# Last feed-forward of an audio tower: ranges taken with the scaling, rounding on ScalarE, clips in bf16 on VectorE, wider gelu, down projection by halves of the tokens

## The chip, the core and the metric

One core of a Trainium2 chip runs the kernel. The core has TensorE for matmuls, VectorE and ScalarE for elementwise work, GpSimd for the rest, and SyncE, whose queue issues the transfers here. The metric is the device time of one execution in microseconds; a profiled execution also gives its span, from the first to the last instruction.

## What is computed

960 tokens (64 sequences of 15) of 256 features pass two layers: attention, a mixture of experts, a second attention and, last, a feed-forward with simulated 8-bit quantisation. Only this last part matters here. `x` is the layer norm of `h`, (960, 256); `W1` is (1024, 256), `W2` is (256, 1024).

```python
def _affine_quantize(x):
    amin, amax = (jnp.min(x), jnp.max(x))
    scale = jnp.maximum((amax - amin) / 255.0, 1e-08)
    zp = jnp.clip(jnp.round(-amin / scale) + QMIN, QMIN, QMAX)
    q = jnp.clip(jnp.round(x / scale) + zp, QMIN, QMAX)
    return (q, scale, zp)

def _qlinear(x, W, b):
    xq, sx, zx = _affine_quantize(x)
    wq, sw = _sym_quantize(W)
    acc = jnp.einsum('bsh,oh->bso', xq - zx, wq)
    return acc * (sx * sw) + b

h = _qlinear(x, W1, b1)
h = jax.nn.gelu(h, approximate=False)
out = _qlinear(h, W2, b2)
```

`QMIN, QMAX` are -128 and 127. The minimum and maximum go over a whole tensor, so that no element can be quantised before the last one is known, once for `x` and once for the 1024 hidden rows. The result is added to `h`.

## The kernel before

It is written engine by engine: each engine has its own list of instructions in program order, and semaphores (`wait_ge`, `then_inc`) tie the lists together. No scheduler moves anything. Activations lie transposed, features on the 128 partitions and tokens along the columns, in two halves of 480 tokens (`NC = 2`, `TC = 480`); a feature block of 128 is a "row" here: 2 for `h` and `x` (`DK`), 8 for the hidden layer (`HM`).

The last feed-forward runs thus. `ln_dve_center` to `ln_dve_scale` do the layer norm; the multiply at L302 writes `hn_dense`. L1422 and L1423 take maximum and minimum of each half. L1450 merges them, GpSimd's `partition_all_reduce` (L1570) does so over the partitions, and `levels` (L1439 to L1446, one column each) makes scale and bounds. L1456 scales on VectorE and rounds by adding the constant `MAGIC`, L1459 clips, both in fp32 in `x_m`; ScalarE's L1035 takes `MAGIC` off again and writes `x_q` in bf16. TensorE multiplies with the quantised weights (L803), first all eight rows of the first half, then those of the second, one PSUM bank of 480 columns at a time; ScalarE applies the gelu bank by bank (L1040) into `hid1`. VectorE takes maximum and minimum of two rows of one half at a time (L1464, L1465). A second all-reduce (L1572) and second levels follow, then for each of the eight rows, both halves together, VectorE's L1474 and L1478 and ScalarE's L1044, which writes `hid_q`. The down projection (L811) goes row by row, and within a row over both halves, so that all four results end with the last row. VectorE adds each result times its scale to `h` (L1486), and SyncE sends out a half of the tokens at a time (L407), 480 KB each. GpSimd adds the bias to `h` beforehand (L1568). On VectorE the waits stand in program order, so that an instruction that waits holds up all those behind it.

## Time and profile before

| | us |
|---|---|
| median of 3 runs | 658.05 |
| lowest and highest | 657.71, 661.8 |
| profiled execution | 662.74 |
| its span | 659.8 |

| engine | busy us | share of the span |
|---|---|---|
| TensorE | 586.7 | 89% |
| VectorE | 331.4 | 50% |
| ScalarE | 243.8 | 37% |
| GpSimd | 98.9 | 15% |

The page gives the busy share over the span in 40 slices; the last two slices of the span are those of the final transfers. Over most of the span TensorE is the engine that works without pause; the last 54 us read differently, and the tables by stage and the timelines are the views for them. A timeline row gives the start, the time from the start of the first to the end of the last of its instructions, the engine and the line; "x2" is the number of instructions merged into the row, and the bracket says how long the engine had been idle and who released it.

### The profile page before, as it was taken

How to read it: one execution, taken by the hardware profiler on the slowest of the kernel's cores; microseconds unless marked ns; L12 is line 12 of the kernel's file. 1: busy time of each engine (PE TensorE's matmuls, PEld its weight loads, DVE VectorE, ACT ScalarE, POOL GpSimd, SP SyncE). 2: the span in 40 equal slices, each digit the busy share in tenths (PEclk: the TensorE clock that was granted, in tenths of full speed). 3: DMA queues.
4: the chain of work that ended last, by engine and by line, in shares of the span. 5: the costliest groups of instructions: out<-in, count | busy, mean ns of one | idle time of the engine just before them, and what ended most of it. 6: DMA issues, size and time to landing. Idle time of an engine off the chain costs nothing.

```text
span 659.8 us, 10435 instructions
## 1 busy us (share of the span) xinstructions
PE 586.7 (89%) x3854; PEld 385.4 (58%) x3855; DVE 331.4 (50%) x524; ACT 243.8 (37%) x383; POOL 98.9 (15%) x78
## 2 busy tenths in 40 slices
PE   9999999999999998978999999999989984689405
PEld 5766666667667565778455455554547754566202
DVE  1345443444644444345344334444216689865796
ACT  0344444444444443230234333344321263464424
POOL 0111011111112111001022221122130004503000
PEclk9999999999999998987999999999988996599667
DMA  9112224041313310020210100001008000000001
GB/s 311 57 48 121 72 112 169 14 183 32 151 40 143 137 45 16 14 61 16 81 33 32 32 26 21 32 32 32 25 21 250 1 1 1 1 2 1 0 0 60
DMA packets 11407, 40.02 MB, mean 61 GB/s; under 512 B 2041, under 2 KB 5809, under 8 KB 10105
## 3 DMA queue, kind: packets, MB, share of 16 engines
q1 hardware_dynamic: 9561, 34.73, 15.0%
q0 software_dynamic: 1824, 4.98, 2.4%
q8 instruction: 16, 0.26, 0.2%
q14 instruction: 6, 0.05, 0.0%
HBM read 35.25 MB, written 4.46 MB: 60 GB/s over the span
## 4 chain that ended last, share of the span: by engine, by line
PE 42%; issue 39%; DVE 9%; POOL 4%; DMA 3%; ACT 2%; POOLq 0%; SPq 0%; DVEq 0%; ACTq 0%
PE ps L595 12%; PE ps L628 8%; PE ps L273 3%; POOL arena L1504 3%; PE ps L613 2%; PE ps L422 2%; PE ps L698 2%; DVE experts L1328 1%; PE ps L257 1%; DMA arena<-ys 1%; PE ps L504 1%; PE ps L746 1%; PE ps L265 1%; DMA arena<-hs,row_in 1%; PE ps L588 1%
## 5 line engine op out<-in xcount | busy, mean ns | idle before, releaser
L595 PE MATMUL ps<-experts,arena 128*64 x304 | 97.0, 462 | 1.2 <-ACT arena L915 1.2
L598 PE MATMUL ps<-arena 128*64 128x352 f32 x304 | 97.0, 462 | 0.0
L447 PE MATMUL ps<-hn,arena 128*128 128x480 f32 x192 | 83.3, 576 | 1.7 <-ACT arena L835 0.7
L1080 DVE TENSOR_TENSOR arena<-ps,arena 120x480 f32<-120x480 f32 x32 | 21.0, 657 | 91.1 <-PE ps L457 90.5
L595 PEld LDWEIGHTS ps<-experts,arena 128*64 128x64 f32 x304 | 40.0, 137 | 42.0 <-issue 24.4
L628 PE MATMUL ps<-experts,arena 128*64 x228 | 54.8, 392 | 5.4 <-issue 2.5
L1504 POOL TENSOR_TENSOR arena<-arena,stat 120x960 f32<-120x960 f32 x16 | 28.8, 1798 | 196.8 <-DVE stat L1094 196.8
L447 PEld LDWEIGHTS ps<-hn,arena 128*128 128x128 f32 x192 | 34.1, 190 | 40.2 <-issue 25.8
L504 PE MATMUL ps<-arena 128*128 128x480 f32 x128 | 56.1, 583 | 1.0 <-ACT arena L874 0.7
L630 PE MATMUL ps<-hn,arena 128*64 128x256 f32 x228 | 54.9, 392 | 0.0
L273 PE MATMUL ps<-mean_w 128*128 128x128 f32 x318 | 49.8, 322 | 1.1 <-DVE eps L1049 1.1
L273 PEld LDWEIGHTS ps<-mean_w 128*128 128x128 f32 x318 | 47.2, 234 | 3.6 <-issue 2.8
L927 ACT ACTIVATE arena<-ps 128x352 f32<-128x352 f32 x38 | 17.6, 464 | 81.3 <-PE ps L598 81.3
L628 PEld LDWEIGHTS ps<-experts,arena 128*64 128x64 f32 x228 | 30.5, 140 | 23.6 <-issue 11.2
L1250 DVE COPY arena<-experts 128x1408 f32 x38 | 33.7, 888 | 15.2 <-issue 9.2
L598 PEld LDWEIGHTS ps<-arena 128*64 128x64 f32 x304 | 40.0, 137 | 0.0
L853 ACT ACTIVATE arena<-arena 120x960 f32<-120x960 f32 x16 | 16.1, 1004 | 63.7 <-DVE arena L1087 63.6
L1520 POOL DMA_INDIRECT ys<-arena,row_out x19 | 18.8, 987 | 138.0 <-DVE arena L1243 138.0
L504 PEld LDWEIGHTS ps<-arena 128*128 128x128 f32 x128 | 23.7, 195 | 22.9 <-issue 22.0
L490 PEld LDWEIGHTS ps<-arena 128*128 128x128 f32 x256 | 31.0, 192 | 6.4 <-issue 6.4
L1243 DVE TENSOR_SCALAR arena<-ps,slot_gate 128x256 f32<-128x256 f32 x19 | 9.2, 483 | 46.0 <-PE ps L630 46.0
L457 PE MATMUL ps<-arena 128*120 128x120 f32 x256 | 30.9, 273 | 0.7 <-ACT arena L840 0.7
(210 smaller groups left out, 994.0 us busy)
## 6 DMA issues: line engine op xcount, KB each, us to landing
experts<-experts_dram SPq DMA_DIRECT2D x8, 2176.0 KB, 8.6
arena<-w_qkv_dram SPq DMA_DIRECT2D x8, 512.0 KB, 3.6
arena<-w_out_dram SPq DMA_DIRECT2D x8, 256.0 KB, 2.6
arena<-ys SPq DMA_DIRECT2D x4, 480.0 KB, 6.8
experts<-w_up_dram SPq DMA_DIRECT2D x1, 1024.0 KB, 10.6
experts<-w_down_dram SPq DMA_DIRECT2D x1, 1024.0 KB, 12.4
arena<-x_patches_dram SPq DMA_DIRECT2D x2, 480.0 KB, 4.9
arena<-x_patches_dram SPq DMA_DIRECT2D x1, 960.0 KB, 7.4
```

The lines of the kernel that those rows point to most:

```text
L273: pe.matmul(bank(b, P), mean_w[:, :], mean_w[:, :], start=True, stop=True)
L447: mm = pe.matmul(bank(banks[n]), w_qkv[:, k, col:col + P], hn[:, k, c * GC:(c + 1) * GC, 0:GRP], start=(k == 0), stop=(k == DK - 1))
L457: mm = pe.matmul(ps[0:2 * GRP, 2 + b, g * 120:(g + 1) * 120], qT[:, c * GC + 4 * b + g, :, :].rearrange("p h q -> p (h q)"), kB[:, 4 * b + ...
L490: mm = pe.matmul(ps[:, 6 + b, g * 120:(g + 1) * 120], vB[:, c * GC + 4 * b + g, :], pT[:, 4 * b + g, :], start=True, stop=True)
L504: mm = pe.matmul(bank(m if last else 4 + m), w_out[:, k, m * P:(m + 1) * P], oT[:, k, c * TC:(c + 1) * TC], start=(k == 0), stop=(k == 1))
L595: pe.matmul(ps[0:HALF, j, 0:FH], x_T[:, b, k, 0:HALF], experts[:, e, k * 2 * F + j * FH:k * 2 * F + (j + 1) * FH], start=(k == 0), stop=(k ...
L598: mm = pe.matmul(ps[HALF:P, j, 0:FH], x_T[:, b, k, HALF:P], up_b[:, k, j * FH:(j + 1) * FH], start=(k == 0), stop=(k == DK - 1))
L628: pe.matmul(ps[0:HALF, 6, 0:D], hid_T[:, b, f, 0:HALF], experts[:, e, W2_AT + f * D:W2_AT + (f + 1) * D], start=(f == 0), stop=(f == 5))
L630: mm = pe.matmul(ps[HALF:P, 6, 0:D], hid_T[:, b, f, HALF:P], down_b[:, f * D:(f + 1) * D], start=(f == 0), stop=(f == 5))
L1080: dve.tensor_tensor(sc[0:120, c, 4 * b:4 * b + 4, :, 0:GRP], ps[0:120, 2 + b, 0:TC].rearrange("p (g r k) -> p g r k", g=4, r=2), mask0[0:1 ...
L1250: dve.tensor_copy(up_b[:, :, part * F:(part + 1) * F], experts[:, e, 0:DK * 2 * F].rearrange("p (k n) -> p k n", k=DK) [:, :, part * F:(pa ...
L1504: pool.tensor_tensor(part, part, stat0[0:120, c, 2, :].unsqueeze(2).broadcast_to([120, 2 * GC, GRP]), ALU.mult).then_inc(prob_set, 1)
```

## The change

Five edits, all in the last feed-forward:

- **Ranges with the scaling.** The multiply of the layer norm becomes `tensor_tensor_reduce`, which also gives the maximum; the minimum is a reduce per row of 480 columns.
- **Rounding by ScalarE.** Scaling and adding `MAGIC` move from VectorE to ScalarE, which starts when the third instruction of `levels` (semaphores `x_inv`, `hid_inv`) is done. `levels` is written anew, with the final factor in it, and again has nine instructions.
- **Bounds in bf16 by VectorE.** VectorE takes `MAGIC` off and applies the lower bound (bf16 out), then the upper bound (bf16 in and out). The hidden rows go in eight pairs of rows of one half, first half first.
- **Wider gelu.** The up projection goes row by row, both halves behind each other in neighbouring banks, and one ScalarE instruction of 960 columns does the gelu of both. The hidden ranges go over 1, 2, 2, 2 and 1 rows.
- **Down projection by halves.** All rows of the first half, then all of the second. ScalarE scales the first half's result and GpSimd adds `h`; VectorE does the second half as before. Each of the four results has its own transfer of 240 KB.

```diff
             for c in range(NC):
-                sp.wait_ge(final, c + 1)
-                sp.dma_start(out[:, :, c * TC:(c + 1) * TC], out_sb[:, :, c * TC:(c + 1) * TC]).then_inc(out_done, 16)
+                for m in range(DK):
+                    sp.wait_ge(final[c], m + 1)
+                    sp.dma_start(out[:, m, c * TC:(c + 1) * TC], out_sb[:, m, c * TC:(c + 1) * TC]).then_inc(out_done, 16)
...
-            for n in range(NC * HM):
-                c, m = n // HM, n % HM
-                if m == 0:
-                    pe.wait_ge(x_q_set, c + 1)
-                if n >= 8:
-                    pe.wait_ge(hid1_set, n - 7)
-                for k in range(DK):
-                    mm = pe.matmul(bank(n % 8), w_up_q[:, k, m * P:(m + 1) * P], x_q[:, k, c * TC:(c + 1) * TC],
-                                   start=(k == 0), stop=(k == DK - 1))
+            for m in range(HM):
+                for c in range(NC):
+                    if m == 0:
+                        pe.wait_ge(x_q_set, c + 1)
+                    if m >= 4 and c == 0:
+                        pe.wait_ge(hid1_set, m - 3)
+                    for k in range(DK):
+                        mm = pe.matmul(bank(2 * (m % 4) + c), w_up_q[:, k, m * P:(m + 1) * P],
+                                       x_q[:, k, c * TC:(c + 1) * TC], start=(k == 0), stop=(k == DK - 1))
                 mm.then_inc(up1_done, 1)
-            pe.wait_ge(hid1_set, HM * NC)
-            for k in range(HM):
-                pe.wait_ge(hid_q_set, k + 1)
-                for c in range(NC):
+            pe.wait_ge(hid1_set, HM)
+            for c in range(NC):
+                for k in range(HM):
+                    if k % 2 == 0:
+                        pe.wait_ge(hid_q_set, c * HM // 2 + k // 2 + 1)
                     for m in range(DK):
...
+            act.wait_ge(x_inv, 1)
             for c in range(NC):
-                act.wait_ge(x_rounded, c + 1)
-                act.activation(x_q[:, :, c * TC:(c + 1) * TC], x_m[:, :, c * TC:(c + 1) * TC], ACT.Copy,
-                               bias=-MAGIC).then_inc(x_q_set, 1)
...
+                act.activation(x_m[:, :, c * TC:(c + 1) * TC], hn_dense[:, :, c * TC:(c + 1) * TC], ACT.Copy,
+                               bias=MAGIC, scale=q_stat[:, 28:29]).then_inc(x_rounded, 1)
+            for m in range(HM):
+                act.wait_ge(up1_done, m + 1)
+                act.activation(hid1[:, m, :].rearrange("p (c t) -> p c t", c=NC),
+                               ps[:, 2 * (m % 4):2 * (m % 4) + 2, 0:TC], ACT.Gelu, bias=b_up[:, m:m + 1],
                                scale=q_stat[:, 20:21]).then_inc(hid1_set, 1)
-            for m in range(HM):
-                act.wait_ge(hid_rounded, m + 1)
-                act.activation(hid_q[:, m, :], hid1[:, m, :], ACT.Copy, bias=-MAGIC).then_inc(hid_q_set, 1)
+            act.wait_ge(hid_inv, 1)
+            for n in range(HM):
+                c, m = n // 4, n % 4 * 2
+                part = hid1[:, m:m + 2, c * TC:(c + 1) * TC]
+                act.activation(part, part, ACT.Copy, bias=MAGIC, scale=q_stat[:, 52:53]).then_inc(hid_rounded, 1)
+            for m in range(DK):
+                act.wait_ge(down1_done, m + 1)
+                if m == 0:
+                    act.wait_ge(hid_step, LEVEL_STEPS)
+                act.activation(out_sb[:, m, 0:TC], bank(m), ACT.Copy, scale=q_stat[:, 21:22]).then_inc(out_scaled, 1)
...
-                ln_dve_scale(dve, 3, c)
-                dve.wait_ge(hn_set, 6 + c + 1)
-                part = hn_dense[:, :, c * TC:(c + 1) * TC]
-                dve.tensor_reduce(q_stat[:, 12 + c:13 + c], part, AX.XY, ALU.max).then_inc(x_range, 1)
-                dve.tensor_reduce(q_stat[:, 14 + c:15 + c], part, AX.XY, ALU.min, negate=True).then_inc(x_range, 1)
...
+                dve.wait_ge(ln_spread, 6 + c + 1)
+                for k in range(DK):
+                    n = 2 * c + k
+                    dve.tensor_tensor_reduce(hn_dense[:, k, c * TC:(c + 1) * TC], ln_xc[:, c, k, :], bank(6 + c),
+                                             1.0, -3e38, ALU.mult, ALU.max,
+                                             accum_out=q_stat[:, 12 + n:13 + n]).then_inc(hn_set, 1)
+                for k in range(DK):
+                    n = 2 * c + k
+                    dve.wait_ge(hn_set, 6 + n + 1)
+                    dve.tensor_reduce(q_stat[:, 16 + n:17 + n], hn_dense[:, k, c * TC:(c + 1) * TC], AX.X, ALU.min,
+                                      negate=True).then_inc(x_range, 1)
...
+            def clip_low(n):
+                c, m = n // 4, n % 4 * 2
+                dve.wait_ge(hid_rounded, n + 1)
+                dve.tensor_scalar(hid_q[:, m:m + 2, c * TC:(c + 1) * TC], hid1[:, m:m + 2, c * TC:(c + 1) * TC],
+                                  MAGIC, q_stat[:, 54:55], ALU.subtract, ALU.max).then_inc(hid_clipped, 1)
+
+            def clip_high(n):
+                c, m = n // 4, n % 4 * 2
+                part = hid_q[:, m:m + 2, c * TC:(c + 1) * TC]
+                dve.wait_ge(hid_clipped, n + 1)
+                dve.tensor_scalar(part, part, q_stat[:, 55:56], None, ALU.min).then_inc(hid_q_set, 1)
+
             for n in range(HM):
...
+                clip_low(n)
+                if n > 0:
+                    clip_high(n - 1)
+            clip_high(HM - 1)
...
+            for m in range(DK):
+                pool.wait_ge(out_scaled, m + 1)
+                part = out_sb[:, m, 0:TC]
+                pool.tensor_tensor(part, part, h[:, m, 0:TC], ALU.add).then_inc(final[0], 1)
```

The lines of the changed kernel are a few higher than those of the kernel before. Three places of the program's order, each before and after; a row is a line, its operation, what it writes and reads, and the semaphores it waits for. In the names, `experts` is the large buffer in which the last feed-forward's tensors lie, `hn` the layer norm's output, `arena` the centred input, `ps` PSUM.

VectorE, layer norm and ranges of one half of the tokens, before:

```order
L293 RECIPROCAL rstd<-rstd 120x4 [waits ln_sd_set]
L302 TENSOR_TENSOR hn<-arena,ps 128x480 [waits ln_spread]
L302 TENSOR_TENSOR hn<-arena,ps 128x480
L1422 TENSOR_REDUCE experts<-hn 128x1 [waits hn_set]
L1423 TENSOR_REDUCE experts<-hn 128x1
```

and after:

```order
L298 RECIPROCAL rstd<-rstd 120x4 [waits ln_sd_set]
L1436 ISA hn,experts<-arena,ps 128x480 [waits ln_spread]
L1436 ISA experts 128x1
L1436 ISA hn,experts<-arena,ps 128x480
L1436 ISA experts 128x1
L1442 TENSOR_REDUCE experts<-hn 128x1 [waits hn_set] x2
```

Each multiply has become two instructions, the second of which writes the accumulated column; the reduce for the maximum is gone, and that for the minimum is split in two.

VectorE, the end of the second `levels` and the first hidden rows, before:

```order
L1445 TENSOR_SCALAR experts<-experts 128x1 [waits hid_step]
L1446 TENSOR_SCALAR experts<-experts 128x1 [waits hid_step]
L1471 TENSOR_TENSOR experts<-experts 128x1 [waits hid_step]
L1474 TENSOR_SCALAR experts<-experts 128x960 x2
L1478 TENSOR_SCALAR experts<-experts 128x960 [waits hid_step]
```

and after:

```order
L1466 TENSOR_SCALAR experts<-experts 128x1 [waits hid_step]
L1467 TENSOR_SCALAR experts<-experts 128x1 [waits hid_step]
L1468 TENSOR_TENSOR experts<-experts 128x1 [waits hid_step]
L1497 TENSOR_SCALAR experts<-experts 128x2x480 [waits hid_rounded,hid_step]
L1497 TENSOR_SCALAR experts<-experts 128x2x480 [waits hid_rounded]
L1504 TENSOR_SCALAR experts<-experts 128x2x480 [waits hid_clipped]
```

The first of the two wide instructions now waits for ScalarE; the lower clip of a pair of rows stands ahead of the upper clip of the pair before it.

ScalarE, from the load of the gelu table to its end, before:

```order
L336 ACT_TABLE_LOAD
L336 ACTIVATE probe<-eps 1x1
L1035 ACTIVATE experts<-experts 128x2x480 [waits x_rounded] x2
L1040 ACTIVATE experts<-ps,arena,experts 128x480 [waits up1_done] x16
L1044 ACTIVATE experts<-experts 128x960 [waits hid_rounded] x8
```

and after:

```order
L341 ACT_TABLE_LOAD
L341 ACTIVATE probe<-eps 1x1
L1042 ACTIVATE experts<-hn,experts 128x2x480 [waits x_inv]
L1042 ACTIVATE experts<-hn,experts 128x2x480
L1046 ACTIVATE experts<-ps,arena,experts 128x960 [waits up1_done] x8
L1053 ACTIVATE experts<-experts 128x2x480 [waits hid_inv]
L1053 ACTIVATE experts<-experts 128x2x480 x7
L1058 ACTIVATE experts<-ps,experts 128x480 [waits hid_step,down1_done]
L1058 ACTIVATE experts<-ps,experts 128x480 [waits down1_done]
```

ScalarE's copies wait for the levels instead of VectorE's clips, the gelus are half as many and twice as wide, and two instructions on the down projection's result are new at its end.

## Rows read from the trace of the kernel before

**Rows 1.** Table by stage; "(x)" counts instructions, then TensorE's granted clock, transfers.

```profile
core 0: us, PE busy (x) PEld busy (x) DVE busy (x) ACT busy (x) POOL busy (x), PEclk, DMA share, GB/s
...
619.30:622.00 2.70, 2.68 (x7) 1.01 (x8) 0.35 (x2) 2.37 (x4) 0.00 (x0) 0.50 0.00 0
622.00:627.40 5.40, 5.29 (x26) 2.35 (x24) 5.40 (x6) 5.40 (x9) 0.00 (x0) 1.00 0.00 0
627.40:639.00 11.60, 0.00 (x0) 0.00 (x0) 11.58 (x11) 3.61 (x6) 0.00 (x0) 0.71 0.00 0
...
644.50:649.30 4.80, 4.76 (x13) 1.71 (x13) 4.80 (x9) 3.64 (x4) 0.00 (x0) 0.50 0.00 0
649.30:654.40 5.10, 4.61 (x21) 1.65 (x19) 3.39 (x6) 3.27 (x4) 0.00 (x0) 0.99 0.00 0
654.40:659.80 5.40, 0.00 (x0) 0.00 (x0) 1.86 (x3) 0.00 (x0) 0.00 (x0) 0.67 0.48 182
```

**Rows 2.** Timeline of VectorE, layer norm, ranges and levels of the input.

```profile
605.97 1.22 DVE L302 TENSOR_TENSOR hn<-arena,ps 128x480 f32<-128x480 f32 x2 [1.41 <-PE ps L281]
607.22 1.15 DVE L1422 TENSOR_REDUCE experts<-hn 128x1 f32<-128x960 f32 x1
608.29 1.14 DVE L1423 TENSOR_REDUCE experts<-hn 128x1 f32<-128x960 f32 x1
609.35 0.17 DVE L293 RECIPROCAL rstd<-rstd 120x4 f32<-120x4 f32 x1
...
614.25 0.16 DVE L1450 TENSOR_REDUCE experts<-experts 128x2 f32<-128x4 f32 x1
614.95 0.16 DVE L1439 TENSOR_TENSOR experts<-experts 128x1 f32<-128x1 f32 x1 [0.55 <-POOL experts L1570]
...
616.61 0.71 DVE L1456 TENSOR_SCALAR experts<-hn,experts 128x960 f32<-128x960 f32 x1
```

**Rows 3.** Timeline of all engines, up projection, gelu and hidden ranges.

```profile
619.32 2.91 PE L803 MATMUL ps<-experts 128*128 128x480 bf16 x7 [8.60 <-ACT experts L1035]
...
620.52 10.49 ACT L1040 ACTIVATE experts<-ps,arena,experts 128x480 f32<-128x480 f32 x16
...
621.93 1.15 DVE L1464 TENSOR_REDUCE experts<-experts 128x1 f32<-128x960 f32 x1 [2.35 <-ACT experts L1040]
...
639.01 0.17 DVE L1468 TENSOR_REDUCE experts<-experts 128x2 f32<-128x16 f32 x1
```

**Rows 4.** Timeline of all engines, quantisation of the hidden rows and down projection.

```profile
642.59 0.77 DVE L1478 TENSOR_SCALAR experts<-experts 128x960 f32<-128x960 f32 x1
643.28 0.71 DVE L1474 TENSOR_SCALAR experts<-experts 128x960 f32<-128x960 f32 x1
643.39 1.00 ACT L1044 ACTIVATE experts<-experts 128x960 bf16<-128x960 f32 x1 [12.38 <-DVE experts L1478]
643.91 0.77 DVE L1478 TENSOR_SCALAR experts<-experts 128x960 f32<-128x960 f32 x1
...
644.54 7.49 PE L811 MATMUL ps<-experts 128*128 128x480 bf16 x24 [17.25 <-ACT experts L1044]
...
651.30 1.90 ACT L1044 ACTIVATE experts<-experts 128x960 bf16<-128x960 f32 x2 [0.32 <-DVE experts L1478]
...
653.67 2.59 DVE L1486 SCALAR_TENSOR_TENSOR experts<-ps,experts,h 128x480 f32<-128x480 f32 x4 [1.71 <-PE ps L811]
```

**Rows 5.** Groups of instructions by line and shape: busy us, mean ns of one, idle.

```profile
L971 ACT ACTIVATE experts<-experts,arena 128x960 f32<-128x960 f32 x4 | 4.2, 1088 | 3.8 <-DVE experts L1328 3.8
L1171 DVE TENSOR_REDUCE arena<-arena 120x64 f32<-120x512 f32 x1 | 0.7, 686 | 0.0
L1440 DVE TENSOR_SCALAR experts<-experts 128x1 f32<-128x1 f32 x2 | 0.3, 154 | 0.1
L1504 POOL TENSOR_TENSOR arena<-arena,stat 120x960 f32<-120x960 f32 x16 | 28.8, 1798 | 196.8 <-DVE stat L1094 196.8
...
L1040 ACT ACTIVATE experts<-ps,arena,experts 128x480 f32<-128x480 f32 x16 | 10.5, 774 | 0.0
```

More of the change, by code:

```diff
@@ L48 @@
 LOGITS_LESS, CHOSEN = 2, 12
+LEVEL_STEPS = 8
+RANGE_ROWS = (0, 1, 3, 5, 7, 8)
 def build(nc, a, out):
@@ L1444, in levels @@
[L1444 to L1447 removed]
+                dve.tensor_scalar(col(4), col(3), 255.0, None, ALU.mult).then_inc(inv_sem, 1)
+                dve.wait_ge(inv_sem, 1)
+                then(dve.tensor_scalar(col(5), col(1), col(4), MAGIC, ALU.mult, ALU.add))
@@ L1479, in _ @@
[L1479 to L1489 removed]
+                part = x_q[:, :, c * TC:(c + 1) * TC]
```

96 lines of the change are left out of this document (40 added, 56 removed).

## Prediction

> **What bounds the kernel now.** The diff touches only the last feed-forward, the last 54 us of a span of 659.8 us, so I read the table by stage first, then the timeline of each stage [rows 1 to 4]. The reader is to see that TensorE, busiest over the whole span, is not what limits here. From 627.4 to 639.0 it does no matmul while VectorE is busy 11.58 of 11.60 us [rows 1]. The stage is one chain in four links: ranges of the layer norm's output on VectorE (605.97 to 614.25), quantisation and up projection (to 621.93), ranges of the hidden rows (to 639.01), quantisation and down projection (final sums from 653.67) [rows 2 to 4]. Then the output leaves until 659.8. TensorE's granted clock is 0.50 (1.2 GHz) when each projection starts, after a stretch without matmuls, and 1.00 (2.4 GHz) from 622.0 and from 649.3, that is 2.7 us and 4.8 us after their starts at 619.32 and 644.54 [rows 1, 3, 4].
>
> The profiled execution took 662.74 us, its span and 2.9 us around it; the median of the runs is 658.05, and their highest 661.8. I work out a difference against the profiled span and take it off the median.
>
> **Link 1, ranges of the input.** Per half of the tokens, before: two multiplies 0.57 apart, then two reduces over 960 columns, 1.07 apart; from 605.97 to the next half's reciprocal at 609.35 that is 3.38 us, and the second half takes about the same to 614.25 [rows 2]. After: two multiplies with the maximum inside (each also an accumulator row, as the program's order shows), then two minima over 480 columns. A reduce over 512 columns takes 0.69, over 960 it takes 1.15, so 480 cost 0.65, and 0.57 apart [rows 2, 5]. The fused multiply stands nowhere in this trace. Below it is the plain multiply, 0.65 (two in 1.22) [rows 2]; above it a multiply and a reduce apart, 1.30. I take the multiply and a one-column instruction, 0.65 + 0.15 = 0.80 [rows 2, 5], since the work per column is that of the multiply. A half is then 2 x 0.80 + 1.22 = 2.82, and both halves save 1.15: the merge of the ranges starts at 613.1. Between the bounds of 0.65 and 1.30, four times, the saving runs from 1.75 down to -0.85.
>
> **Link 2, to the first hidden range.** The merge still needs GpSimd, and the levels still take nine one-column instructions: 0.70 and 1.66 us [rows 2]. But ScalarE's rounding now starts behind the third (0.55 us in, three of the nine), so the other six are hidden behind it. Levels at 613.8, rounding of 128x960 from 614.4: with a scale column 1.09 each [rows 5], and 0.99 apart, since two of 1.00 without a column are 0.90 apart [rows 4]. Levels end at 615.46, the first rounding at 615.5. Then the two clips on VectorE: the lower with fp32 in, 0.71 as the scaling before [rows 4]; the upper with bf16 in and out. For that one no row exists. Bounds: 0.15, a one-column instruction, and 0.71, the same number of columns in fp32 [rows 4, 5]; I take the middle, 0.43. So the first half is ready at 616.65 and, 0.15 later (as 644.39 to 644.54 [rows 4]), the up projection starts at 616.8 instead of 619.32; the second half follows at 617.95.
>
> In exchange the first gelu now needs both halves of a row. It starts 1.2 us after its last pair of matmuls starts (619.32 to 620.52 [rows 3]): 619.15. Its 128x960 takes 1.09 as the ScalarE row of that size, against 2 x 0.656 for two halves [rows 3, 5]; the first range starts at 620.3 instead of 621.93. Links 1 and 2 together: -1.6.
>
> The Trainium skill, "VectorE: DVE Perf Modes", section "The perf-mode tier table", has a bf16 clip in SBUF at four columns a cycle, and its breakdown with a fixed 150 cycles gives an estimate of 0.41 us; no run here shows it. By it the sum would be what it is with my 0.43.
>
> **Link 3, ranges of the hidden rows.** Before, 16 reduces of 960 columns, 1.07 apart: 17.08 us from 621.93 to 639.01 [rows 3]. The same columns in 4 reduces of 960 and 6 of 1920 (1.07 and 1.00 more for 960 further columns) take 4.28 + 12.4 + 0.1 = 16.8, only 0.3 less. But this link can now stall. VectorE is through with row 0 at 622.45 and then wants rows 1 and 2. At the half clock a row's four matmuls take 1.6 us (seven in 2.91 [rows 3]), the third row's end at 621.95, its gelu at 623.45: a stall of 1.0. At the full clock gelus run 0.99 apart, and the third is done at 622.2: none. Before, two half-row gelus fed 2.1 us of reducing and even the half clock kept up. I do not know at which moment the clock comes up behind a start at 616.8 with a gap in it, so I take 0.5 (0 to 1.0). The merge is at 637.55 instead of 639.01: -1.45.
>
> **Link 4, quantisation and down projection.** Before, 639.01 to 653.67: levels, then two VectorE instructions per row, 0.63 + 0.69 apart, eight times; ScalarE's copy and the last matmuls [rows 4]. After: levels at 638.2, ScalarE from 638.8, done with pair n at 639.9 + 0.99n. VectorE needs 0.63 + 0.36 = 0.99 per pair, so both are even. The first upper clip stands behind the second lower one in VectorE's order: lower clip 1 at 640.9, upper clip 0 done at 641.95, TensorE at 642.1, 2.4 us sooner than before. The last upper clip ends at 648.3. With 0.71 instead of 0.43 per upper clip, arrival is 1.26 apart and the last ends at 650.4.
>
> TensorE's 32 matmuls take 0.40 us each at the half clock and 0.20 at the full one. At the half clock it cannot keep up (1.6 us per pair against 0.99). If the clock comes up after 4.8 us as before, 12 are done at 646.9 and 20 more end at 650.9; after 2.7 us, as in the up projection, at 649.9. I take 650.4. Arrival alone would allow 648.3 + 0.15 + 0.8 = 649.25. The final sums on VectorE are now two, not four: 650.35 to 651.7 (four took 2.59 [rows 4]), against 656.26.
>
> The first half's output is off this path. Its sixteenth matmul is done near 647.8, ScalarE is free at 646.8, two scalings (at most 0.77 each, a gelu of that shape: 0.656 apart plus what two neighbours overlap) and two GpSimd additions of half 1.80 us [rows 5] end near 650.8, before the second half. Had VectorE been kept for them, they would stand among its clips. Should GpSimd be 0.9 us later than that, it sets the end.
>
> **The tail.** From the last sum to the end: 659.8 - 656.26 = 3.5 us. The last transfer is now 240 KB rather than 480; the window's 182 GB/s at a busy share of 0.48 are 379 GB/s while moving [rows 1], so 240 KB less save 0.65. End at 651.7 + 2.85 = 654.55, **5.25 us less: 652.8 us**, or 0.8%.
>
> **Rivals.**
> - *All small unknowns fall well*: the accumulator row is free (-0.6), the clock is up in time for link 3 (-0.5) and early in link 4 (-0.5): 651.2. The row 0.15 is a guess and both stretches of half clock are read from one execution; against it, it takes all three.
> - *The fused instructions cost what their parts do*: 1.30 per multiply (+2.0), upper clips at 0.71 (+0.55 in link 2, +1.0 in link 4): 656.4. The fp32 rows speak for it; the columns read once speak against it.
> - *ScalarE becomes the bound of link 4*: no overlap between its roundings, 1.09 x 8 against 0.99 x 8: at most +0.8, 653.6. Under this stands a rule of the Trainium skill, "ScalarE: Activation LUTs", section "Rules for kernel authors": multiply and add belong on VectorE. Row by row the trace agrees (0.71 there against 1.00 here), but before the change VectorE was the slower of the two per row.
> - *TensorE stays at the half clock through the down projection*, because it starts on sparser arrivals: 32 x 0.40 = 12.8 us from 642.1 ends at 654.9, 4.5 later: 657.3, so the gain is gone. Against it: its start is fully loaded, as before, when the clock did rise.
> - *Slower than before*: VectorE takes one column per cycle for bf16 outputs, like the reduces, 1.15 per clip. Link 2 has two lower and two upper clips on the path (+2.3); in link 4 a pair then takes 1.08 + 1.08 = 2.16, the last clip ends near 657.3 and TensorE near 658.3, 7.9 later: 663.0. It decides from about 0.35 us above my price per clip. Fp32 clips at 0.77 speak against it; no row has a bf16 output on VectorE.
>
> **Chances.** Forecast, with the ScalarE rival inside it (651.5 to 655) 0.58; all falls well (below 651.5) 0.25; parts' price 0.08; half clock 0.04; slow clips 0.05. One per cent is 6.6 us, about what a measurement of this kernel can tell from no change; the forecast lies within it. Faster by over 1% is the second case, 0.25; slower by over 1% (above 664.6) needs slow clips and more, 0.03; the rest 0.72. The range of 8 in 10 goes from 650.5 (the second case, with TensorE waiting for arrivals alone) to 656.6 (the parts' price).
>
> **What would show it.** Right, if the merge of the input's ranges starts near 613.1 less the start of its link, the fused row lasts about 0.65 and 0.15, the hidden ranges take 16.8 us and at most one stall of 1.0 after row 0, the down projection starts about 4.5 us behind the merge and runs 7 to 9 us, and the last output leaves 2.85 us before the end. Wrong, if VectorE waits more than once in link 3, if bf16 clips exceed 0.5, if GpSimd's addition is the last to release a transfer, or if the granted clock is 0.50 beyond the middle of the down projection.

## The result and the profile after

| | before | after |
|---|---|---|
| median of 20 runs each, us | 659.45 | 655.96 |
| lowest and highest, us | 656.67, 663.7 | 649.88, 658.32 |
| profiled execution, us (span) | 662.74 (659.8) | 656.37 (654.3) |

Over all runs the ratio is 0.9929, with a 95% interval of 0.9907 to 0.9951: 0.7% less. (The two medians alone stand at 0.9947: the runs after fall into two groups, 8 from 649.88 to 652.99 and 12 from 655.68 to 658.32.) Against the median of 658.05 from which the prediction started that is 653.4 us, where it said 652.8. "Within 1%" came true.

Runs of one kernel spread by up to 1.3%, and profiles differ by up to 7.3 us in the part ahead of the change (last section). All links are therefore counted from the first multiply of the last layer norm, which starts at 605.97 before and at 605.88 after, to the end of the span: 53.8 us before, 48.4 after, 5.4 less.

The timeline of VectorE after, from that multiply to the levels. The columns are those of [rows 2], and the rows answer to them:

```profile
605.88 0.66 DVE L1436 CUSTOM_DVE_ANT_0 hn<-arena,ps 128x480 f32<-128x480 f32 x1 [1.41 <-PE ps L286]
606.46 0.08 DVE L1436 DVE_READ_ACCUMULATOR2_ANT experts<- 128x1 f32 x1
606.46 0.65 DVE L1436 CUSTOM_DVE_ANT_0 hn<-arena,ps 128x480 f32<-128x480 f32 x1
607.03 0.08 DVE L1436 DVE_READ_ACCUMULATOR2_ANT experts<- 128x1 f32 x1
607.03 1.21 DVE L1442 TENSOR_REDUCE experts<-hn 128x1 f32<-128x480 f32 x2
608.15 0.17 DVE L298 RECIPROCAL rstd<-rstd 120x4 f32<-120x4 f32 x1
...
611.96 0.16 DVE L1472 TENSOR_REDUCE experts<-experts 128x2 f32<-128x8 f32 x1
613.15 0.21 DVE L1459 TENSOR_SCALAR experts<-experts 128x1 f32<-128x1 f32 x1 [1.03 <-POOL experts L1596]
```

The fused multiply costs what the plain one does, 0.57 from start to start, and the accumulator row starts together with the next instruction, so that it costs nothing. A half lasts 2.27 us (605.88 to 608.15), where it lasted 3.38 [rows 2]. Then VectorE waits 1.03 for GpSimd.

The timelines of TensorE, ScalarE and VectorE after, up projection and hidden ranges; they answer to [rows 3]:

```profile
616.36 9.59 PE L809 MATMUL ps<-experts 128*128 128x480 bf16 x32 [6.83 <-DVE experts L1481]
618.42 1.15 ACT L1046 ACTIVATE experts<-ps,arena,experts 128x960 f32<-128x960 f32 x1 [2.56 <-PE ps L809]
619.61 1.15 DVE L1486 TENSOR_REDUCE experts<-experts 128x1 f32<-128x960 f32 x1 [2.26 <-ACT experts L1046]
620.02 1.15 ACT L1046 ACTIVATE experts<-ps,arena,experts 128x960 f32<-128x960 f32 x1 [0.45 <-PE ps L809]
620.68 1.14 DVE L1487 TENSOR_REDUCE experts<-experts 128x1 f32<-128x960 f32 x1
622.81 2.15 DVE L1486 TENSOR_REDUCE experts<-experts 128x1 f32<-128x1920 f32 x1 [0.99 <-ACT experts L1046]
...
637.41 0.16 DVE L1490 TENSOR_REDUCE experts<-experts 128x2 f32<-128x10 f32 x1
```

Behind row 0 VectorE stands still for 0.99 us, until the gelus of rows 1 and 2 are done. There is no other stall up to the merge at 637.41.

All engines after, quantisation and down projection, beside [rows 4]:

```profile
638.70 8.00 ACT L1053 ACTIVATE experts<-experts 128x960 f32<-128x960 f32 x8 [10.63 <-DVE experts L1461]
640.81 0.72 DVE L1497 TENSOR_SCALAR experts<-experts 128x960 bf16<-128x960 f32 x1 [0.20 <-ACT experts L1053]
641.45 0.46 DVE L1504 TENSOR_SCALAR experts<-experts 128x960 bf16<-128x960 bf16 x1
642.06 8.56 PE L818 MATMUL ps<-experts 128*128 128x480 bf16 x32 [16.11 <-DVE experts L1504]
647.50 0.84 DVE L1504 TENSOR_SCALAR experts<-experts 128x960 bf16<-128x960 bf16 x2
647.96 2.59 POOL L1602 TENSOR_TENSOR experts<-experts,h 128x480 f32<-128x480 f32 x2 [9.93 <-ACT experts L1058]
649.42 2.81 SPq L413 DMA_DIRECT2D out_dram<-experts  x4
650.52 1.34 DVE L1514 SCALAR_TENSOR_TENSOR experts<-ps,experts,h 128x480 f32<-128x480 f32 x2 [2.18 <-PE ps L818]
```

A pair of rows arrives every 1.01 us. TensorE starts at 642.06 and the last sum ends at 651.86; GpSimd's second addition, done at 650.55, comes before it, and the output leaves 2.4 us behind that sum.

The table by stage after, as [rows 1]; the number behind the five engines is the granted clock:

```profile
619.00:622.00 3.00, 3.00 (x9) 1.19 (x8) 2.21 (x2) 2.10 (x3) 0.00 (x0) 0.50 0.00 0
622.00:627.40 5.40, 3.95 (x19) 1.66 (x17) 4.59 (x3) 5.40 (x6) 0.00 (x0) 0.99 0.00 0
...
637.40:642.00 4.60, 0.00 (x0) 0.00 (x0) 3.59 (x14) 3.30 (x4) 0.36 (x1) 0.50 0.00 0
642.00:645.90 3.90, 3.84 (x10) 1.46 (x11) 3.90 (x9) 3.90 (x5) 0.00 (x0) 0.50 0.00 0
645.90:650.50 4.60, 4.60 (x23) 2.06 (x21) 2.44 (x6) 2.01 (x3) 2.54 (x2) 0.99 0.05 19
```

TensorE again starts both projections at 1.2 GHz and is given 2.4 GHz 5.7 and 3.9 us after their starts.

### The profile page after: what moved, and what is told of

Same layout as the page of the kernel before. It is cut to its first block, busy times and chain, and to the rows that moved or that the text cites. A ratio compares the mean times of both kernels' runs of the same rounds, so it can differ in the third digit from the quotient of the medians.

```text
span 654.3 us, 10430 instructions
## 1 busy us (share of the span) xinstructions
PE 591.2 (90%) x3854; PEld 389.5 (60%) x3855; DVE 325.1 (50%) x520; ACT 243.7 (37%) x377; POOL 101.5 (16%) x80
## 4 chain that ended last, share of the span: by engine, by line
PE 45%; issue 35%; DVE 10%; POOL 4%; DMA 3%; ACT 2%; SPq 0%; POOLq 0%; DVEq 0%; ACTq 0%
PE ps L601 12%; PE ps L634 8%; PE ps L278 4%; POOL arena L1530 3%; PE ps L619 2%; PE ps L704 2%; PE ps L428 2%; DVE experts L1342 2%; PE ps L262 1%; PE ps L270 1%; DMA arena<-ys 1%; PE ps L510 1%; PE ps L752 1%; PE ps L818 1%; DVE experts L1486 1%
```

## The experiments

Each undoes or changes one thing in the changed kernel; only the three of the last part do several at once. In the tables 0 is the first multiply of the last layer norm; "ranges" is the merge of the input's ranges, "hidden" that of the hidden ranges, "first sum" and "last sum" are VectorE's final sums (start of the first, end of the last). Every row is one profiled execution; whole times are compared only where several executions were timed.

| kernel | ranges | up projection | first hidden range | hidden | down projection | first sum | last sum | end |
|---|---|---|---|---|---|---|---|---|
| before | 8.29 | 13.36 | 15.97 | 33.05 | 38.58 | 47.71 | 50.30 | 53.79 |
| after | 6.09 | 10.48 | 13.73 | 31.54 | 36.18 | 44.65 | 45.99 | 48.39 |
| e1_no_fused | 8.29 | 12.20 | 15.45 | 33.26 | 37.90 | 46.42 | 47.77 | 50.18 |
| e2_rows_11222 | 6.09 | 11.20 | 14.45 | 31.18 | 35.83 | 45.29 | 46.63 | 50.34 |
| e3_halves_up | 6.09 | 10.65 | 13.23 | 30.31 | 34.96 | 44.22 | 45.56 | 47.99 |
| e4_bias_late | 6.09 | 10.00 | 13.25 | 31.05 | 35.75 | 44.45 | 45.79 | 48.20 |
| e6_round_vector | 6.09 | 10.64 | 13.89 | 31.14 | 37.09 | 46.71 | 48.05 | 52.41 |
| e7_down_rows | 6.09 | 10.80 | 14.04 | 31.85 | 36.50 | 44.77 | 47.36 | 49.77 |
| e9_warm_less | 6.09 | 13.55 | 15.75 | 32.47 | 40.08 | 46.63 | 47.97 | 50.39 |
| e11_sums_vector | 6.09 | 10.88 | 14.13 | 31.92 | 36.57 | 42.77 | 45.98 | 48.38 |
| e10_best | 6.09 | 13.55 | 15.57 | 32.66 | 40.85 | 47.40 | 48.74 | 51.16 |
| e12_best | 6.09 | 10.01 | 12.04 | 29.12 | 33.75 | 41.49 | 42.83 | 45.98 |

### What the fused multiply is worth

```diff
-                    dve.tensor_tensor_reduce(hn_dense[:, k, c * TC:(c + 1) * TC], ln_xc[:, c, k, :], bank(6 + c),
...
+                ln_dve_scale(dve, 3, c)
+                dve.wait_ge(hn_set, 6 + c + 1)
+                part = hn_dense[:, :, c * TC:(c + 1) * TC]
+                dve.tensor_reduce(q_stat[:, 12 + c:13 + c], part, AX.XY, ALU.max).then_inc(x_range, 1)
+                dve.tensor_reduce(q_stat[:, 16 + c:17 + c], part, AX.XY, ALU.min, negate=True).then_inc(x_range, 1)
```

> The changed kernel with the ranges of the input as before: plain multiplies, then maximum and minimum over 960 columns. Times are from the first multiply of that link (605.88 in the changed kernel = 0). Theory: the fused instructions alone shortened the link, so the merge of the ranges comes at 8.3 as in the kernel before instead of 6.1 (+2.2). GpSimd's reduction, which in the changed kernel began 0.63 us behind the merge and in the kernel before 0.14, then begins 0.14 behind it again, so the first hidden range starts only 1.7 later than in the changed kernel (at 15.4 instead of 13.7), and so does the end. Rival (the link is shorter for another reason, such as an earlier square root): merge stays within 0.5 of 6.1.

Measured: ranges 2.20 later than after, exactly where they were before. Of that, 1.79 reach the end (50.18 against 48.39); most of the rest is a wait for GpSimd that the changed kernel has and this one does not. GpSimd's timeline in this kernel has the reduction 0.30 behind the merge, after 7.43 us idle:

```profile
596.99 5.90 POOL L1588 TENSOR_SCALAR h<-h,arena 128x480 f32<-128x480 f32 x4 [22.13 <-DVE arena L293]
610.32 0.38 POOL L1590 PARTITION_ALL_REDUCE experts<-experts  x1 [7.43 <-DVE experts L1466]
```

### Why GpSimd answers later

After the change the reduction at 612.75 starts 0.79 behind the merge, 5.72 us behind the last of four bias additions on the same engine. The first row is from the changed kernel, the second from e2_rows_11222, where nothing was changed up to there:

```profile
612.75 0.37 POOL L1596 PARTITION_ALL_REDUCE experts<-experts  x1 [5.72 <-DVE experts L1472]
...
609.41 0.37 POOL L1596 PARTITION_ALL_REDUCE experts<-experts  x1 [6.44 <-issue]
```

The trace of the changed kernel also holds two instructions MODIFY_POOL_CONFIG on GpSimd, for the line of the reduction, at 607.22 and 607.25, right behind the last addition. This kernel moves the additions behind the reduction.

```diff
+            pool.wait_ge(x_range, 5)
+            pool.partition_all_reduce(q_stat[:, 24:26], q_stat[:, 8:10], P, RMAX).then_inc(x_all, 1)
             for c in range(NC):
...
                     pool.tensor_scalar(part, part, b_down[:, m:m + 1], None, ALU.add).then_inc(h_biased, 1)
-            pool.wait_ge(x_range, 5)
-            pool.partition_all_reduce(q_stat[:, 24:26], q_stat[:, 8:10], P, RMAX).then_inc(x_all, 1)
```

> The changed kernel with GpSimd's four additions of the bias moved behind its first reduction over the partitions. Theory: the 0.63 us from merge to reduction come from GpSimd, which had changed its configuration at 607.25 after the last addition and was not ready before 612.75; with the additions moved away it begins 0.14 behind the merge, everything after it comes 0.5 earlier. Rival (the reduction itself, or its wait, takes that long after this merge): 0.63 stays.

Measured: the reduction is 0.30 behind the merge again, and up projection and hidden ranges come 0.48 and 0.49 sooner. The timeline of GpSimd:

```profile
612.32 0.38 POOL L1591 PARTITION_ALL_REDUCE experts<-experts  x1 [33.77 <-DVE experts L1472]
619.60 5.89 POOL L1596 TENSOR_SCALAR h<-h,arena 128x480 f32<-128x480 f32 x4 [6.90 <-issue]
```

The delay has moved with the switch: now the additions, which wait for nothing that the profile shows ("issue"), start 6.90 us behind the reduction, and the two MODIFY_POOL_CONFIG stand between, at 612.65 and 612.68. So half a microsecond of the fused multiply's gain is lost because the merge now comes sooner than GpSimd can turn from additions to the reduction. Half a microsecond is the least of it: in the eight executions with the fused multiply and the additions first, the reduction starts 5.72 to 6.44 us behind the additions and 0.79 to 1.51 behind the merge, and the changed kernel's profile has the lowest of each. The Trainium skill, "GPSIMD Engine Reference", section "2.1 Instruction dispatch", tells of about 6 us for the first call of a freshly loaded kernel; the 5.7 to 7.2 us here (the longest in e10_best) lie around that, though no run here shows what GpSimd does in that time. Only 0.19 of the 0.49 is left at the end, as the clock in the down projection rose 0.5 later behind its start than after the change.

### The stall in the hidden ranges

```diff
-RANGE_ROWS = (0, 1, 3, 5, 7, 8)
+RANGE_ROWS = (0, 1, 2, 4, 6, 8)
```

> The changed kernel with the hidden ranges over 1, 1, 2, 2, 2 rows instead of 1, 2, 2, 2, 1; same instructions, same columns. Theory: the idle 0.99 us behind row 0 is VectorE asking for two more rows while TensorE is at the half clock; asking for one closes it, so first range to merge takes 16.8 us instead of 17.8, and the end comes 0.5 to 1.0 earlier. Rival (VectorE waits for ScalarE, whatever it asks for): the idle time moves to the next group and 17.8 stays.

Measured: VectorE's second range now begins without any idle time, and the link lasts 16.73 us instead of 17.80. Not all of this is the order of the rows: the clock rose 3.3 us behind the start of the up projection here, 5.7 in the changed kernel, and e6_round_vector below, with the changed kernel's rows and the clock up after 3.6, stalls for only 0.43. The changed kernel's own trace speaks for the order all the same: its second gelu (row 1) starts at 620.02 and ends at 621.17, before VectorE is through with row 0, and its fourth ends at 623.90, about when VectorE would ask for rows 2 and 3 (623.9, an estimate from the 4.25 us that the first two rows take here). The second range here, and below it the one behind the stall in e6_round_vector:

```profile
617.34 1.14 DVE L1487 TENSOR_REDUCE experts<-experts 128x1 f32<-128x960 f32 x1
618.40 1.14 DVE L1486 TENSOR_REDUCE experts<-experts 128x1 f32<-128x960 f32 x1
...
619.98 2.15 DVE L1486 TENSOR_REDUCE experts<-experts 128x1 f32<-128x1920 f32 x1 [0.43 <-ACT experts L1046]
```

The end nevertheless is later (50.34). GpSimd was 0.72 later still with its reduction (1.51 behind the merge), the clock rose 5.9 us behind the start of the down projection, and the last transfer landed late (3.7 us behind the last sum, against 2.4). The last of these was seen in this one execution only, and its cause is open.

The next kernel takes back the order of the halves: one gelu per bank, ranges over two rows of one half.

```diff
-            for m in range(HM):
-                for c in range(NC):
+            for n in range(NC * HM):
+                c, m = n // HM, n % HM
...
+                act.activation(hid1[:, m, c * TC:(c + 1) * TC], bank(n % 8), ACT.Gelu, bias=b_up[:, m:m + 1],
+                               scale=q_stat[:, 20:21]).then_inc(hid1_set, 1)
```

> The changed kernel with the up projection, gelu and hidden ranges as before: first half of the tokens first, 16 gelus of 480 columns, 16 reduces of 960. Theory: the wider gelu lost here. The first range needs two gelus of the first half only and starts 2.6 us after the up projection, at 13.1 instead of 13.7, never stalls, and takes 17.1 instead of 17.8: merge of the hidden ranges 1.3 earlier than in the changed kernel (30.2 instead of 31.5), end 0.6 to 1.3 earlier. Rival (the forecast's reading, that the wide gelu brings the first range forward): first range at 14 or later and merge not earlier than 31.5.

Measured: first hidden range 0.50 sooner (the first of its two gelus of 480 columns runs beside matmuls, one of 960 waits for four of them), link 17.08 without a stall, so the hidden ranges are merged 1.23 sooner. With the clock as it was, the wider gelu with its order of rows was a loss; the next section has a run that shows the reverse at the full clock. Only 0.40 of it reaches the end, because TensorE's clock rose only 5.5 us behind the start of the down projection.

### Is it the half clock that makes the stall?

Matmuls of a constant by itself, whose result nobody reads, were put into TensorE's waits: 90 calls ahead of the up projection and 111 ahead of the down projection, in groups behind the semaphores of the levels and clips.

```diff
+            keep_warm(pe, 36, 0)
+            for wait, n in (((x_range, 4), 12), ((x_all, 1), 8), ((x_inv, 1), 16), ((x_rounded, 1), 10), ((x_clipped, 1), 8)):
+                pe.wait_ge(*wait)
+                keep_warm(pe, n, 0)
             pe.wait_ge(w_q_set, 2)
```

> The changed kernel plus 176 small extra matmuls (128x128x128, into free banks, results unused) in the two stretches in which TensorE idles: 6.8 us ahead of the up projection and the last 11 us ahead of the down projection. Theory: the granted clock is then 1.00 from the start of both projections. The stall of 0.99 behind row 0 goes (first range to merge 16.8 instead of 17.8), the first gelu comes 0.3 earlier, and the down projection, 8.6 us long at the half clock first, keeps up with the clips: first final sum 0.9 us after the last clip's end, that is 10.9 behind the merge instead of 13.1. End 3.2 to 3.6 earlier. Rival (the down projection is held by the clips in any case): only the stall of 1.0 and the 0.3 go.

Measured: 679.4 us; far too many. Each call is two matmuls, and they stood in the way of the projections:

```profile
606.96 20.27 PE L278 MATMUL ps<-mean_w 128*128 128x128 f32 x180
627.07 6.64 PE L813 MATMUL ps<-experts 128*128 128x480 bf16 x32
```

What the run does show is that at the full clock the projection takes 6.64 instead of 9.59 us, and that the hidden ranges then last 16.73 us without a stall, in the same order of rows. So the stall is due to the half clock, as the shorter stall of e6_round_vector, with an earlier rise, also says.

With half the calls (45 and 53):

> The changed kernel plus extra matmuls again (results unused), now 45 ahead of the up projection and 53 ahead of the down projection, since the 128x128 ones measured 0.111 us each at the full clock. In the run with too many of them both projections ran at the full clock (32 matmuls in 6.3 us), but started 13 and 17 us late behind them. Theory: now they fit into the idle time, up projection starts as in the changed kernel (10.5 from the first multiply of the link), the first range 0.3 earlier, first range to merge 16.7 instead of 17.8, merge 1.3 earlier, down projection keeps up with the clips (first final sum 10.9 to 11.2 behind the merge instead of 13.1). End at 45 instead of 48.4. Rival: they still stand in the way or do not lift the clock, end not before 48.

Measured: the projections still start late, the up projection at 13.55 instead of 10.48 (90 matmuls, 10.22 us), the hidden ranges again last 16.73, and the end is at 50.39. From the start of the up projection to the hidden merge it is 18.92 us here, with the wider gelu; e10_best, which has the old gelu by halves and is at the full clock as well, takes 19.11 (e5_warm and e8_all give the same two numbers). So at the full clock the wider gelu is 0.2 faster, where at the half clock it was 1.4 slower (21.06 against the 19.66 of e3_halves_up).

### The division of the work between ScalarE and VectorE

Hidden rows as before the change, but still by pairs of one half: VectorE scales, rounds and clips in fp32, ScalarE only takes the constant off.

```diff
-                act.activation(part, part, ACT.Copy, bias=MAGIC, scale=q_stat[:, 52:53])
+                dve.tensor_scalar(part, part, q_stat[:, 52:53], MAGIC, ALU.mult, ALU.add)
+                dve.tensor_scalar(part, part, q_stat[:, 42:43], q_stat[:, 43:44], ALU.max, ALU.min)
+                act.activation(hid_q[:, m:m + 2, c * TC:(c + 1) * TC], hid1[:, m:m + 2, c * TC:(c + 1) * TC], ACT.Copy,
+                               bias=-MAGIC).then_inc(hid_q_set, 1)
```

> The changed kernel with the hidden rows quantised as before, VectorE scaling and clipping in fp32, ScalarE taking the constant off and writing bf16, still by pairs, first half first (two one-column instructions more). Theory: a pair again takes 1.32 us instead of 1.01, so the down projection starts 1.3 us later behind the levels (two added instructions in it), arrivals end 3.6 later and the first final sum comes about 2.4 later than in the changed kernel, since there TensorE's half clock, not the arrivals, set it. Rival (the half clock sets the end in both): first final sum later by the 1.3 of the start only, or less.

Measured, from the hidden merge: down projection at 5.95 instead of 4.64, first sum at 15.57 instead of 13.11. TensorE, at the full clock, now waits for ScalarE ahead of its last eight matmuls, and the first half's sums on GpSimd come so late that they hold back the transfers of the second half, which stand behind them in SyncE's order:

```profile
640.54 7.50 PE L818 MATMUL ps<-experts 128*128 128x480 bf16 x24 [17.93 <-ACT experts L1052]
648.37 1.88 PE L818 MATMUL ps<-experts 128*128 128x480 bf16 x8 [0.33 <-ACT experts L1052]
649.85 2.36 POOL L1605 TENSOR_TENSOR experts<-experts,h 128x480 f32<-128x480 f32 x2 [14.64 <-ACT experts L1058]
651.07 2.48 SPq L413 DMA_DIRECT2D out_dram<-experts  x4
```

The new division is thus worth 2.46 us in the down projection and, since it also brings the additions forward, 2 more in the tail (4.36 against 2.40). Of the 2.46, 0.25 are two one-column instructions that this kernel needs in addition. A rule of the Trainium skill, "ScalarE: Activation LUTs", section "Rules for kernel authors", has multiply and add on VectorE. Row by row that holds here (0.71 against 1.00), but as one of two steps on two engines the slower row was the better place.

### The down projection by halves

Rows again in the outer loop, so that all four results end together; four sums on VectorE, rounding and clips by rows.

```diff
-            for c in range(NC):
-                for k in range(HM):
+            for k in range(HM):
+                pe.wait_ge(hid_q_set, k + 1)
+                for c in range(NC):
```

> The changed kernel with the down projection and the quantisation of the hidden rows by rows, both halves together, four final sums on VectorE and four transfers of 240 KB; ScalarE's scaling and GpSimd's addition are left out since VectorE does all four sums. Theory: down projection as long as in the changed kernel (8.5 us), then four sums instead of two: last sum ends 1.2 later, and the transfers are as small, so the end is 1.2 to 1.4 later. Rival (the first half's way over ScalarE and GpSimd already sets the end in the changed kernel): end the same.

Measured, from the hidden merge: first sum at 12.92, but the last ends at 15.51 instead of 14.45, since VectorE has four sums behind each other. The tail stays at 2.41.

```profile
643.62 2.59 DVE L1506 SCALAR_TENSOR_TENSOR experts<-ps,experts,h 128x480 f32<-128x480 f32 x4 [1.99 <-PE ps L817]
```

Halves are worth 1.06 us, of which about 0.2 (an estimate) is the clock: it rose 4.3 us behind the start here, against 3.9, and by the list under link 4 below a microsecond of that costs half of one. Whether ScalarE and GpSimd are needed for that, the next kernel asks: all four sums on VectorE, the first half's two as soon as they are there.

```diff
-                act.activation(out_sb[:, m, 0:TC], bank(m), ACT.Copy, scale=q_stat[:, 21:22]).then_inc(out_scaled, 1)
...
+                dve.scalar_tensor_tensor(out_sb[:, m, c * TC:(c + 1) * TC], bank(n), q_stat[:, 21:22],
+                                         h[:, m, c * TC:(c + 1) * TC], ALU.mult, ALU.add).then_inc(final[c], 1)
...
-                pool.tensor_tensor(part, part, h[:, m, 0:TC], ALU.add).then_inc(final[0], 1)
```

> The changed kernel with all four final sums on VectorE, first half first; ScalarE's scalings and GpSimd's additions at the end are left out because VectorE does that work. Theory: VectorE is idle for 2.2 us between the last clip and the third sum, and two sums take 1.34, so the end is the same within 0.2, and the first half's transfers start no later. Rival (they stand in the way of the clips or of the second half): end 0.6 to 1.3 later.

Measured: the same end, 48.38 against 48.39, though two differences cancel in that: the hidden merge came 0.38 later (GpSimd's reduction was 1.18 behind the merge), and the clock rose 3.3 us behind the start of the down projection instead of 3.9. VectorE is through with its clips when the first half is done, and idle again before the second:

```profile
648.95 1.34 DVE L1510 SCALAR_TENSOR_TENSOR experts<-ps,experts,h 128x480 f32<-128x480 f32 x2
650.82 1.34 DVE L1510 SCALAR_TENSOR_TENSOR experts<-ps,experts,h 128x480 f32<-128x480 f32 x2 [0.53 <-PE ps L818]
```

### All that paid, together

Halves in the up projection, the bias additions behind the reduction, and constant matmuls ahead of both projections, in three amounts: 90 and 94 calls (e8_all), 45 and 53 (e10_best), 22 and 25 (e12_best, whose expectation says 27; its first half is shown).

```diff
+            keep_warm(pe, 10, 0)
+            for wait, n in (((x_range, 4), 2), ((x_all, 1), 2), ((x_inv, 1), 4), ((x_rounded, 1), 3), ((x_clipped, 1), 1)):
+                pe.wait_ge(*wait)
+                keep_warm(pe, n, 0)
```

> The changed kernel with three things at once: up projection, gelu and hidden ranges by halves as before, the bias additions behind the first reduction, and the small extra matmuls ahead of both projections. Theory: 0.5 from GpSimd, 1.3 to 1.8 from the up projection by halves at the full clock, 2.2 from the down projection at the full clock: 4 to 4.5 us less than the changed kernel, a ratio of about 0.986 to the kernel before. Rival (they overlap): no better than the extra matmuls alone, 3.3 us.

Measured: 676.43 us, ratio to before 1.0249 (1.0206 to 1.0291).

> Three things on top of the changed kernel: up projection, gelu and hidden ranges by halves as before; GpSimd's bias additions behind its first reduction; the smaller number of extra matmuls. Theory: up projection at 10.0, first range at 12.2 to 12.5, 17.1 long, merge at 29.5, first final sum 11 behind it, end at 44.5 from the first multiply: 3.9 less than the changed kernel, a ratio of 0.987 to the kernel before. Rival: the parts overlap and it is no better than the extra matmuls alone.

Measured: 657.36 us, ratio 0.9951 (0.9922 to 0.998). The projections start at 13.55 and 40.85, later than without the matmuls (10.48 and 36.18 in the changed kernel).

> The last try with the same three things, up projection by halves as before, bias additions behind the first reduction, and extra matmuls, now 22 and 27 of them: the trace shows that one call is two matmuls, 0.22 us at the full clock, so that the runs before held twice the work intended and their projections started 3.5 and 4 us late behind it. Theory: up projection at 10.0 from the first multiply, full clock from its start, first range at 12.3, merge at 29.4, down projection at 33.9 at the full clock, first final sum 11 behind the merge, end at 44.5, 3.9 less than the changed kernel; ratio to the kernel before 0.987. Rival: the full clock is not granted on so little extra work, and the end is at 47.5 to 48, as by halves alone.

Measured: 651.78 us beside 661.29 for the kernel before on that chip, ratio 0.9882 (0.9829 to 0.9935). Up projection at 10.01, as in e4_bias_late, and both projections at the full clock. TensorE, GpSimd, SyncE and VectorE in the last stage:

```profile
611.37 6.64 PE L813 MATMUL ps<-experts 128*128 128x480 bf16 x32
635.10 7.84 PE L825 MATMUL ps<-experts 128*128 128x480 bf16 x32
640.47 3.23 POOL L1609 TENSOR_TENSOR experts<-experts,h 128x480 f32<-128x480 f32 x2 [9.30 <-ACT experts L1065]
642.56 2.47 SPq L413 DMA_DIRECT2D out_dram<-experts  x4
642.85 1.34 DVE L1521 SCALAR_TENSOR_TENSOR experts<-ps,experts,h 128x480 f32<-128x480 f32 x2 [1.38 <-PE ps L825]
```

It beats the kernel before, and in the profiles its last stage is 2.4 us shorter than that of the changed kernel (45.98 against 48.39). The intervals of the two ratios overlap, and each was timed beside runs of its own of the kernel before, so that in whole times the second step is likely but not shown. I had looked for the first sum 11 us behind the hidden merge and the end at 44.5; they came at 12.37 and 45.98. The last clip does end 11.0 behind the merge, but from there to the first sum it is another 1.4, the idle time in its row, for the last matmuls. The tail, 3.15, is again GpSimd's: its two additions took 3.23 us and SyncE could not issue the first transfer before 642.56. By e11_sums_vector they could go to VectorE, and by the 18.92 against 19.11 above the wider gelu would have suited this kernel's clock better than the halves; neither was run together with it.

## Why the prediction was right

Each link, as the prediction's text puts it, against what was measured (us; starts as differences within one profile):

| link | predicted | measured | difference |
|---|---|---|---|
| 1, first multiply to merge of ranges | 7.13 | 6.09 | -1.04 |
| 2, merge to first hidden range | 7.2 | 7.64 | +0.44 |
| 3, hidden ranges | 17.25 | 17.81 | +0.56 |
| 4, hidden merge to first sum | 12.8 | 13.11 | +0.31 |
| sums | 1.35 | 1.34 | -0.01 |
| tail | 2.85 | 2.40 | -0.45 |
| whole | 48.58 | 48.39 | -0.19 |

The total was right within 0.2 us, and part of that is luck: terms were wrong by up to 1 us and cancelled.

- **Link 1** saved 2.20, outside my bounds (from 0.85 lost to 1.75 saved). The step that failed is the sum "2 x 0.80 + 1.22 = 2.82". I added whole durations (0.65, and 0.15 for the accumulator), while rows on VectorE follow each other 0.57 apart and the accumulator's 0.08 lie beside the next row. My lower bound made the same error. That the fused row costs as much as a plain one was right, and the rival "cost what their parts do" fell.
- **Link 2**: the bf16 clip took 0.47 (I took 0.43; the lower clip 0.71 to 0.72 as taken). The estimate of 0.41 from the Trainium skill, "VectorE: DVE Perf Modes", section "The perf-mode tier table", is near it too. What I had not counted is GpSimd's 0.49: from the merge to the levels I took the 0.70 of [rows 2], and it was 1.19 (611.96 to 613.15). I had not asked how long GpSimd had been free before its answer (7.44 us in the kernel before, 5.72 after); that idle time had hidden the switch, and a sooner merge took the cover away. Against it, the first range came 3.25 behind the start of the up projection, where I had 3.5.
- **Link 3**: the stall stands where it was expected, after row 0, and its 0.99 is the upper bound (1.0) rather than the 0.5 that I took. I had left open when the clock rises; it was at 622.1, when VectorE was already waiting. The experiments at the full clock (e5_warm, e9_warm_less) confirm the mechanism. That the gelu had a cheaper form, the old one (e3_halves_up), I did not see: my sum has the first range 3.5 behind the start of the up projection, where [rows 3] have 2.61, and still I never weighed the wider gelu as an edit of its own.
- **Link 4** held in nearly each number: down projection at 642.06 (said 642.1), a pair every 1.01 (0.99), last clip at 648.34 (648.3). The clock rose 3.9 us after its start, between the 2.7 and 4.8 that I had read. Over the kernels with this order of halves, the start of the down projection and the first sum of its second half lie 8.07 us apart where the clock rose after 3.3 (e11_sums_vector), 8.47 after 3.9 (after), 8.70 after 4.4 (e4_bias_late), 9.26 after 5.5 (e3_halves_up) and 9.46 after 5.9 (e2_rows_11222): each further microsecond at 1.2 GHz costs half a microsecond, as my 32 matmuls of 0.40 and 0.20 have it. "TensorE stays at the half clock" did not come. ScalarE's eight roundings took 8.00, so "ScalarE becomes the bound" fell too, and with bf16 clips at 0.47 the case slower than before. Of the three things in "all small unknowns fall well", the free accumulator row came true and the two on the clock did not.
- **GpSimd's part at the end** did not set it, as said: it ended at 650.55 (said 650.8), 1.31 before the last sum, where my figures left 0.9. The additions were mis-sized, 1.43 and 1.19 where I had 0.9 each, but the first half's scalings started at 647.21, sooner than the 647.8 that I took, and that made up for it.
- **Tail**: 2.4, as transfers of 240 KB land in 2.0 us, where those of 480 KB took 3.1. I took off 0.65, only the time for which the bytes move.

## What to carry to other kernels

Price a chain on one engine by the distance from start to start, and rows of one column or accumulator reads by what lies beside them; durations in series made a gain look half its size. When a step ends sooner, look at how long each engine that it calls has been idle before its answer, since that idle time may hide a switch. After a change has put work on several engines, take its parts out one at a time: here three were worth 1 to 2.5 us each, and one (the wider gelu) was a loss that the sum hid, and a loss only as long as TensorE stood at the half clock.

## What was not expected of the hardware

**GpSimd beside VectorE's clips.** The two final additions of 128x480 took 2.35 to 2.37 us where no more than 0.15 us of bf16 clips ran beside them (e2_rows_11222, e3_halves_up, e4_bias_late, e9_warm_less, e10_best), 2.54 with 0.32 beside them (e1_no_fused), 2.59 with 0.38 (after) and 3.23 with 1.0 (e12_best; the end of a clip with fp32 in and the two clips below). GpSimd loses 0.2 us where it shares 0.3 to 0.4, and 0.9 where it shares 1.0.

```profile
640.63 0.84 DVE L1511 TENSOR_SCALAR experts<-experts 128x960 bf16<-128x960 bf16 x2
```

In e6_round_vector the additions ran beside VectorE's two fp32 sums of 128x480 from PSUM and took 2.36. The Trainium skill, "GPSIMD Engine Reference", section "1. Specifications", tells of an SBUF interface shared with VectorE and contention with its instructions in a 2-port mode; that agrees, though no run here varied the overlap by itself.

**The clock earlier in the kernel differs between executions.** Kernels with the same instructions in the first 590 us reach the last layer norm between 598.9 (e7_down_rows) and 606.2 us (e11_sums_vector). The table by stage of after, and below it of e7_down_rows, for two stretches far from the change:

```profile
280.00:305.00 25.00, 22.63 (x139) 22.03 (x139) 14.16 (x38) 5.40 (x10) 0.00 (x0) 0.65 0.15 40
480.00:500.00 20.00, 17.78 (x94) 12.53 (x91) 5.01 (x16) 3.56 (x4) 5.88 (x5) 0.74 0.31 85
```

```profile
280.00:305.00 25.00, 21.44 (x150) 20.84 (x148) 15.05 (x44) 4.13 (x9) 0.00 (x0) 0.73 0.15 40
480.00:500.00 20.00, 14.80 (x101) 11.17 (x102) 7.53 (x20) 2.46 (x3) 4.89 (x5) 1.00 0.63 172
```

In the second stretch the one had 0.74 of the clock and the other all of it, though by then the two are not at the same place of the program. The 20 runs of the changed kernel say the same for one kernel: the 8 short ones have a mean clock of 0.943 to 0.955, the 12 long ones of 0.926 to 0.941. This moves a whole time by more than any single part of the change did, so that one time of a kernel (650.72 for e7_down_rows, whose last stage is 1.4 us longer than after's) says nothing of its last stage.
